# First iteration of a DLRM tower: one-hots from f32 ids instead of int32 ids

**Trace summary.** One profiled execution on the slowest core, in us unless ns is written; L12 is line 12 of the kernel. 1 busy time (PEld: TensorE's weight loads), 2 busy tenths in 40 slices (PEclk: granted clock), 3 DMA queues, 4 the chain that ended last, 5 costly groups with the idle time before them and its releaser, 6 DMA issues.

```text
span 387.2 us, 14238 instructions
## 1 busy us (share of the span) xinstructions
PE 334.3 (86%) x6036; PEld 303.7 (78%) x6036; DVE 220.1 (57%) x716; ACT 130.6 (34%) x258; POOL 260.5 (67%) x279
## 2 busy tenths in 40 slices
PE   0466756999769998899999999999999999998956
PEld 0365645999659996799879997999789988997745
DVE  5569971788136871379437861788266925850110
ACT  1153430344222442232523342333323333332412
POOL 5777777772777747777677777777777777777000
PEclk9989885999989998999999999999999999999999
DMA  7994284321423123241412324132413133122000
GB/s 202 251 252 143 68 215 133 108 58 36 133 59 111 50 70 116 53 110 53 137 48 64 100 66 132 54 110 64 134 54 108 49 75 131 51 53 69 9 5 0
DMA packets 19163, 36.15 MB, mean 93 GB/s; under 512 B 8562, under 2 KB 11130, under 8 KB 19134
## 3 DMA queue, kind: packets, MB, share of 16 engines
q0 software_dynamic: 8704, 17.84, 18.0%
q1 hardware_dynamic: 10430, 17.88, 15.8%
HBM read 35.69 MB, written 0.01 MB: 92 GB/s over the span
## 4 chain that ended last, share of the span: by engine, by line
PE 84%; issue 8%; DMA 2%; ACT 2%; DVE 2%; POOL 2%; POOLq 0%
PE group_ps L365 35%; PE mlp_ps L412 14%; PE gram_ps L390 14%; PE group_ps L376 8%; PE mlp_ps L421 7%; PE mlp_ps L429 2%; DMA emb<-tbl,idx 2%; PE mlp_ps L400 2%; POOL emb L336 2%; DVE onehot L605 1%; ACT embT L483 1%; DVE table_lo L612 1%; ACT zT L531 1%; ACT table_hi L483 0%; DMA idx<-ids 0%
## 5 line engine op out<-in xcount | busy, mean ns | idle before, releaser
L336 POOL DMA_INDIRECT emb<-tbl,idx x272 | 259.8, 955 | 96.7 <-issue 80.8
L605 DVE TENSOR_SCALAR onehot<-pids,table_row 125x256 fp32r<-125x256 int32 x576 | 177.6, 383 | 38.7 <-PE group_ps L365 35.1
L483 ACT ACTIVATE embT<-group_ps 128x256 f32<-128x256 f32 (+3 forms) x160 | 88.4, 581 | 149.5 <-PE group_ps L365 96.6
L365 PE MATMUL group_ps<-onehot,table_hi 125*128 125x256 f32 x576 | 87.3, 296 | 22.8 <-DVE table_lo L612 15.2
L365 PEld LDWEIGHTS group_ps<-onehot,table_hi 125*128 125x128 f32 x576 | 76.6, 198 | 23.8 <-issue 19.1
L365 PE MATMUL group_ps<-onehot,table_lo 125*128 125x256 f32 x576 | 82.9, 288 | 0.0
L390 PE MATMUL gram_ps<-embT 128*32 128x27 f32 x4096 | 58.2, 199 | 21.9 <-issue 17.8
L628 DVE STREAM_TRANSPOSE grams<-gram_ps 128x864 f32<-128x864 f32 x16 | 17.3, 1083 | 104.5 <-PE gram_ps L390 104.5
L365 PEld LDWEIGHTS group_ps<-onehot,table_lo 125*128 125x128 f32 x576 | 76.6, 198 | 0.0
L390 PEld LDWEIGHTS gram_ps<-embT 128*32 128x32 f32 x4096 | 48.9, 113 | 33.1 <-issue 29.4
L412 PE MATMUL mlp_ps<-zT,w_sb 128*128 128x256 f32 (+1 forms) x288 | 59.9, 357 | 0.6 <-ACT zT L483 0.6
(11 more groups left out here) (26 smaller groups left out, 40.7 us busy)
## 6 DMA issues: line engine op xcount, KB each, us to landing
pids<-picked_ids SPq DMA_DIRECT2D x8, 640.0 KB
emb<-tbl,idx POOLq DMA_INDIRECT x272, 2.5
pids<-picked_ids SPq DMA_DIRECT2D x8, 512.0 KB, 3.9
stage<-tbl SPq DMA_DIRECT2D x3, 448.0 KB
w_sb<-tbl SPq DMA_DIRECT2D x3, 448.0 KB
feat<-dense_x SPq DMA_DIRECT2D x8, 128.0 KB, 2.1
zT<-dense_x SPq DMA_DIRECT2D x8, 128.0 KB
w_sb<-w_pairs SPq DMA_DIRECT2D x1, 512.0 KB
```

The lines of the kernel that those rows point to most:

```text
L336: nc.gpsimd.indirect_dma_start(out=emb[t][:, n, :], out_offset=None, in_=tables[f], in_offset=bass.IndirectOffsetOnAxis(ap=idx[t][:, f:f + ...
L365: mm = pe.matmul(group_ps[n % 2][:, 0:NB], part[0:ROWS, k, c, :], onehot[k % OH_BUFS][0:ROWS, c, :], start=(r == 0 and c == 0), stop=(r == ...
L483: return nc.scalar.activation(o, x, ACT.Copy)
L605: last = nc.vector.tensor_scalar(onehot[k % OH_BUFS][0:ROWS, c, :], pids[0:ROWS, k, :], table_row[0:ROWS, c:c + 1], None, ALU.is_equal)
```

**Starting point.**

- time, median of 3 runs: 389.75 us (389.66 to 392.26)
- profiled execution: time, span: 389.36 us, 387.2 us
- busy over the span: TensorE, VectorE, ScalarE, GpSimd: 86%, 57%, 34%, 67%
- 40 to 50 us: TensorE and VectorE busy, DMA share: 8.00 us, 9.80 us, 0.24
- 54 to 60 us: TensorE and VectorE busy, DMA share: 1.20 us, 1.69 us, 1.06
- 60 to 68 us: TensorE and VectorE busy, granted clock: 5.68 us, 1.86 us, 0.50
- 68 to 113 us: TensorE and VectorE busy, granted clock: 39.54 us, 25.59 us, 0.98

**Computes.**

```python
# 26 tables, 2048 rows of ids, D = 128
e = stack([tbl_f[ids[:, f]] for f in range(26)], axis=1)      # 2048 x 26 x 128
c = concatenate([e, dense_x[:, None, :]], axis=1)             # 2048 x 27 x 128
z = einsum('bfd,bgd->bfg', c, c)[:, triu_i, triu_j]           # 351 dot products a row
h = concatenate([z, dense_x], axis=1)
h = maximum(h @ W_top1 + b_top1, 0)                           # 479 -> 512
h = maximum(h @ W_top2 + b_top2, 0)                           # 512 -> 256
y = h @ W_top3                                                # 256 -> 1
```

**Patch.** In iteration 0 alone, ScalarE turns the ids into f32 in place, in the two halves in which they are loaded, and subtracts 8 times the partition's number. VectorE then compares f32 with the constant c, the chunk's number, where it compared int32 with a row number per partition. The one-hots of later iterations, the three that iteration 0 builds for iteration 1 among them, are built as before.

```diff
+            nc.gpsimd.iota(row0_int[:], pattern=[[0, 1]], base=0, channel_multiplier=-CHUNKS).then_inc(s_rows, 1)
...
+            def first_ids(h):
+
+                act.wait_ge(s_pids[h], 16)
+                part = slice(HALVES[h][0], HALVES[h][-1] + 1)
+                nc.scalar.activation(pidf[:, part, :], pids[:, part, :], ACT.Identity,
+                                     bias=row0[:, 0:1]).then_inc(s_pidf[h], 1)
...
-            act.wait_ge(s_rows, 1)
+            act.wait_ge(s_rows, 2)
+            copy(row0[:], row0_int[:]).then_inc(s_row0, 1)
             copy(table_row[:], row_int[:]).then_inc(s_table_row, 1)
+            act.wait_ge(s_row0, 1)
+            for h in range(2):
+                first_ids(h)
             iteration(0, FIRST, None, None)
...
-                        dve.wait_ge(s_pids[h], i * 16 + 16)
+                        if first_batch(i):
+                            dve.wait_ge(s_pidf[h], 1)
+                        else:
+                            dve.wait_ge(s_pids[h], i * 16 + 16)
...
-                    last = nc.vector.tensor_scalar(onehot[k % OH_BUFS][0:ROWS, c, :], pids[0:ROWS, k, :],
-                                                   table_row[0:ROWS, c:c + 1], None, ALU.is_equal)
+                    if first_batch(i):
+                        last = nc.vector.tensor_scalar(onehot[k % OH_BUFS][0:ROWS, c, :], pidf[0:ROWS, k, :],
+                                                       float(c), None, ALU.is_equal)
+                    else:
+                        last = nc.vector.tensor_scalar(onehot[k % OH_BUFS][0:ROWS, c, :], pids[0:ROWS, k, :],
+                                                       table_row[0:ROWS, c:c + 1], None, ALU.is_equal)
```

More of the change, by code:

```diff
@@ L170, in dlrm_tower @@
         table_row = sb("table_row", [P, CHUNKS])
+        row0_int = sb("row0_int", [P, 1], I32)
+        row0 = sb("row0", [P, 1])
+        pidf = pids.bitcast(F32)
         feat = sb("feat", [P, NB])
@@ L203, in dlrm_tower @@
         s_table_row = sem("s_table_row")
+        s_row0 = sem("s_row0")
+        s_pidf = [sem(f"s_pidf{h}") for h in range(2)]
         s_staged = [sem(f"s_staged{k}") for k in range(NP_)]
```

**Forecast.** TensorE was taken to set the pace from iteration 1 on, with iteration 0's one-hots partly on the path to the end. 389.75 less 3.6 for the picks and 0.7 for the Gram waits gave 385.4 us, range 381.8 to 390.2.

**Effect.** The edit saved 0.63% of the run time.

| | before | with the change |
|---|---|---|
| median of 22 runs each, same session | 390.52 us (385.82 to 392.44) | 388.61 us (384.86 to 392.73) |
| profiled execution: time, span | 389.36 us, 387.2 us | 388.34 us, 386.2 us |
| end of pick 8, from the chain | 50.11 us | 48.46 us |
| first transposes of z, from the chain | 67.86 us | 66.33 us |
| 34th gather (the last of iteration 0) issued | 46.35 us | 49.27 us |

The ratio is 0.9937, 95% interval 0.9908 to 0.9967: faster, by 0.3 to 0.9%. Runs that were disturbed are left out of this ratio, not of the medians. Of 390.52 us the ratio makes 2.5 us (1.3 to 3.6); the medians lie 1.9 us apart.

A forecast was written before the change was run, and what follows sets the result against it.

The forecast's parts named there:

- about 3.6 us off pick 8: Picks of iteration 0: following picks 4 to 8 with faster one-hots, pick 8 was to end about 3.6 us sooner.
- the rate of short f32 copies: VectorE one-hots: 0.29 ns an element from copies of 2 to 64 elements; 190 ns per comparison, 1.5 us in place of 2.5.
- Three one-hots back to back ahead of pick 8: Iteration 0, VectorE: three one-hots follow one another ahead of pick 8, part of the 3.6 us taken off there.
- The 0.7 us from the Gram waits: TensorE's 6.6 us of unexplained waits at the Gram matmuls, taken for late instructions behind weight loads, shrink; 0.7 us subtracted.
- the conversion does not delay the first low table: ScalarE's conversion adds some 1.1 us ahead of the first one-hot; the faster rate regains it before the first low table.
- way to no gain: Two cases: f32 comparison stays at 316 ns, about 390.4 us; or Gram waits end with the loads as before, 389.7 us.
- What was to stay put: Iteration 0: GpSimd's gathers still land near 49 us, so the weight loads stay where they were.

**Why the forecast was right in direction and too large.**

**The outcome and its cause.** The forecast took 4.3 us off, from 389.75 to 385.4 us. The change took 1.9 us off the median (390.52 to 388.61) and 2.5 us by the ratio (0.9937, interval 0.9908 to 0.9967). The cause of the gain is that the picks of iteration 0, in which TensorE multiplies the tables with the one-hots, end sooner: from the start of pick 0 to the end of pick 8 it took 34.94 us before and 33.05 with the change in the profiled executions, and the stage behind, up to the first transposes of z, took 17.75 and 17.87 us. That shorter one-hots are enough for this, without anything else in the change, is shown by the kernel before with the one-hots 3 to 8 shortened by a quarter (six of their eight comparisons) and no conversion: 33.15 us and 17.54 us, ratio 0.9943 (0.9895 to 0.9991). That chain and median both moved by 1.9 us is partly chance: pick 0 started 0.24 us later with the change, and the profiled span fell by 1.0 us.

**The step that failed: "about 3.6 us off pick 8".** Pick 8 ended 1.65 us sooner, and the chain up to it was 1.89 us shorter. The term was mis-sized in three ways: the length of a one-hot, how many of them TensorE waits for, and TensorE's own speed, which it left out.

- A one-hot was to shrink from 2.5 to 1.5 us, by the rate of short f32 copies. It shrank to 1.82: 0.71 us, not 1.0. The rate came from copies of 2 to 64 elements; the same view of the kernel before has one of 176 elements, which took 286 ns, 0.93 ns an element from 64 on and not 0.29:

```profile
L638 DVE COPY z<-grams 128x176 f32<-128x176 f32 x16 | 4.6, 286 | 1.1
```

- Six one-hots were shortened, but few lie on the chain. TensorE waited for one-hots ahead of picks 4, 5 and 6 only (2.24, 1.60 and 1.42 us before; 1.63, 0.86 and 1.38 with the change). From pick 4 to pick 6 two of them give 0.77 us together (8.74 to 7.97), since VectorE then waits 0.83 us for ScalarE's split of table 6:

```profile
36.75 2.40 DVE L636 TENSOR_TENSOR table_lo<-w_sb,table_hi 125x1024 fp32r<-125x1024 f32 x2 [0.83 <-ACT table_hi L489]
```

- Behind pick 6 the shorter one-hots give nothing directly: what is left there, 8.53 to 7.43 us, is the length of pick 6 itself, 3.26 to 2.16. "Three one-hots back to back ahead of pick 8" was true of VectorE, but TensorE was not waiting for the last two: with only one-hots 3, 7 and 8 shortened the time did not fall (ratio 1.0015). With only 4 to 6 shortened (ratio 0.9997) they did bind: in that trace pick 8 waited 0.62 us, until 0.1 us after VectorE's last low table, which queues behind one-hots 7 and 8.
- TensorE's speed took and gave about as much as the one-hots. Up to pick 4 the change won nothing (17.67 and 17.65 us): one-hot 4 gave its 0.71 us (from the end of pick 2 to the start of pick 4 5.35 us before, 4.64 with the change), but pick 2 ended 13.01 us after the start of pick 0 instead of 12.32, with a group of four transposes at 0.97 us instead of 0.60 on the way. That reads like the lower clock, though the granted clock is recorded as 1.00 from 14 to 20 us in both kernels. A loss of this kind comes without the change too: in the kernel before with only one-hots 4 to 6 shortened pick 2 ended after 13.88 us, and up to there that kernel is the one before. At pick 6 the clock gave 1.1 us: 0.50 granted before, 1.00 with the change, after idle times of 1.42 and 1.38 us. The sum, 0.71 + 0.77 - 0.69 + 1.10, is the 1.89 us by which the chain shortened. So 1.5 us are the one-hots' own; the rest is TensorE's speed.

**Is the clock's part owed to the change?** Not shown. The low stretch at pick 6 was there in the three kernels whose one-hots 4 to 6 were all long, and absent in three with one-hots 3 to 8 all short; but the change with int32 ids and the same quick one-hots had two low stretches and a chain of 35.52 us. The mean granted clock of whole runs speaks for a share: of the runs that enter the ratios, the two kernels with short one-hots and all weight loads had a median of 0.965 (23 runs) where the kernel before had 0.961 (19) in the same session, and without the weight loads it was 0.973 (12) against 0.965 (8). Runs of one kernel differ along with the clock by more than the change is worth: among the 18 runs of the change that enter its ratio, the six with a mean granted clock of 0.973 or more had a median of 385.9 us, the three at 0.960 389.8. The Trainium skill, "TensorE: Matmul & The Clock Gate", part 1, has the array throttled by default and released by activity. The records agree in that they hold two levels, 0.5 and 1; what released the clock at pick 6 in one kernel and not in the other they do not show, since nearly equal idle times led to either.

**The 0.7 us from the Gram waits did not come.** The forecast took these waits of TensorE, 6.6 us that no releaser explains, for late instructions prolonged by the weight loads, and had them shrink. Their total went from 6.6 to 7.2 us. Leaving 1.4 MB of the loads out took them to 6.1 us in the kernel before and 5.6 with the change, so the loads explain little. In the kernel before, one packet of an instruction queue (q8) falls into each of the microseconds from 56, 60 and 64 us, and the waits end at 59.24, 62.91 and 66.36 us; with the change the packets fall into those from 51, 57 and 62 us, and the waits end at 54.00, 59.59 and 64.69 us. So late instructions remain the likely reading; it was not tested by itself.

**Right:** the conversion does not delay the first low table (13.93 us against 13.69; ScalarE still waited 1.13 us for the table to land after it). The shift at the end of the picks passes on to the end in the main: 1.65 us at pick 8, 1.5 at the z transposes, 1.0 in the span. So neither way to no gain that the forecast named came true: the comparison did get quicker, and the Gram waits did not end at the same moment as before.

**What was to stay put and did not:** the forecast had the gathers land as before and the weight loads start as before. GpSimd's gathers were slowed, the last of iteration 0 issued at 49.27 instead of 46.35 us, and the weight loads began 3.0 us later (52.49 against 49.48 us). About 1.0 us of this comes from twelve gathers beside quick comparisons, 80 ns each; most of the rest from gathers that met the subtraction of a low table (two took 1.96 us, where the longest before took 1.72). That looked like the place where the gain went. But with the kernel before's one-hots shortened instead, that gather was issued at 47.11 us, the loads began at 50.0 us, and chain and stage were the same within 0.3 us, so the delay cost nothing visible.

**What to carry to other kernels.**

Price a faster instruction by the chain, wait by wait, and ask at each place who would be waited for next: of six one-hots shortened by 0.71 us each, 1.5 us lay on the chain of the picks. Where the gain sought is below 1%, compare the granted clock of the same matmuls in both traces before crediting the code: one pick at half clock cost 1.1 us here. And split a change that swaps two things at once; here int32 ids compared with the constant took 300 ns and f32 ids 299, so the conversion to f32 was not what made the comparison quick.

**What the runs showed of the hardware.**

- A comparison of 125x256 on VectorE took 383 to 385 ns with a number per partition and 299 to 300 with a constant, with int32 and f32 ids alike in the second case; f32 ids with a number per partition were not run. The Trainium skill, "VectorE: DVE Perf Modes", section "Mode 2×_2P — use both read ports for one tensor", ties the two-per-cycle mode to a second operand that is not a tensor; the runs fit this if a number per partition counts as a tensor, but no run shows which mode either comparison ran in. "DVE: scalar operands, raw-bit mode, write accounting and state across instructions", section "Scalar operands", says that such a number does not take up the second tensor stream; here the int32 comparison with it took 83 ns more than the one with a constant (383 against 300).
- These quick comparisons slowed GpSimd's gathers from 944 to about 1024 ns each, with int32 and f32 alike. The Trainium skill, "SBUF — State Buffer", section "SBUF: two separate sides", has the two engines lock a shared pair of ports and the loser wait out the whole instruction; the delay is there, but 80 ns is far less than one comparison of 299 ns. Beside a low-table subtraction of 1.21 to 1.23 us a gather took up to 1.96 us, 1.02 us more.
- The Gram matmuls' waits persist with 1.4 MB less of weight loads: 6.1 of 6.6 us in the kernel before, 5.6 of 7.2 us with the change.
